# Attention scores in 128-row pieces over two half buffers, and the router's front moved among the attention steps

### What does this kernel compute?

```python
x = x + _layernorm(attn(_layernorm(x), w_qkv, w_out))
x = x + _layernorm(ffn(_layernorm(x), ...))

# attn, per head and window c
scores = jnp.einsum('bhcqd,bhckd->bhcqk', qc, kcat) / HD ** 0.5
scores = jnp.where(mask[None, None], scores, -jnp.inf)
attn = jax.nn.softmax(scores, axis=-1)
out = jnp.einsum('bhcqk,bhckd->bhcqd', attn, vcat)
...
# ffn
t = x * jax.lax.rsqrt(mean(x * x) + EPS) * norm_scale
logits = t @ gate_w + gate_b
top_v, top_i = jax.lax.top_k(logits, 2)
probs = jax.nn.softmax(top_v, axis=-1)
for each expert: h = _swiglu(t @ w1 + b1); y = h @ w2 + b2; acc += w[:, e] * y
return x + acc
```

### Which lines change?

- Score pieces (`q`): psS is two halves of 512 columns that take turns. A piece is the previous window's 512 keys or up to 512 keys of the own window, so a step from the second window on has 16 pieces and not 8. A piece waits for the maximum of the piece two turns earlier. The matmul reads 128 partitions and not 64; the added rows of the query are zeroed first (`zero`), those of the key are ones.
- Router's front: for the first 12 token tiles the statistics, the normalized rows, the transposes in fp32 and the logits are entries of ORDER, spread over the steps (`xstat` ... `xq`, `t2`, `qT`, `gate`, `ge`). x1 is taken from where it lies in SBUF; xres is gone.
- The last four tiles have a pipeline of their own after the last step, each with two PSUM banks of its own.
- The residual add is one VectorE operation; the mean is folded in by GpSimd (`xprep`), for the last four tiles by ScalarE.
- The expert weights' SBUF places are put over wqk, wvb, t1fm, qaug and kaug, and their first loads start when those are last read.
- wqk is loaded ahead of wvb; the first memsets write pairs as fp32; the first step's order is other.

```diff
+dt, nt = 0.92 / pieces(g), ...
+for i in range(pieces(g)):
+    add(g + 0.03 + dt * i, "q", g, i)
...
 elif what == "q":      # TensorE
-    e.wait_ge(mx_ok, 8 * g + n)
-    if c > 0:
-        e.matmul(psS[:, 0:512], q, kaug[0:64, h0:h0 + W], start=True, stop=True)
-    e.matmul(psS[:, 512:512 + 128 * (qt + 1)], q, kaug[0:64, h1:h1 + 128 * (qt + 1)], ...)
-    e.matmul(psS[:, 512 + 128 * qt:512 + 128 * (qt + 1)], idb[:, :], mqb[:, :], ...)
+    if (g, n) in FREE:
+        by, count = FREE[g, n]
+        e.wait_ge(mx_ok if by == "max" else hlc_ok, count)
+    if own:
+        e.matmul(psS[:, b0:b0 + 128 * (qt + 1)], q, kaug[:, h0:h0 + 128 * (qt + 1)], start=True, stop=False)
+        e.matmul(psS[:, b0 + 128 * qt:b0 + 128 * (qt + 1)], idb[:, :], mqb[:, :], ...)
+    else:
+        e.matmul(psS[:, b0:b0 + 512], q, kaug[:, h0:h0 + W], start=True, stop=True)
...
 elif what == "q":      # VectorE
-    e.tensor_reduce(mxv[...], psS[:, klo:512 + 128 * (n % 4 + 1)], AX.X, OP.max)
+    e.tensor_reduce(mxv[:, m:m + 1], psS[:, b0:b0 + w], AX.X, OP.max).then_inc(mx_ok, 1)
...
+elif what == "qT":     # TensorE, also gate
+    for kc in range(4):
+        tr = e.transpose(psP[1][:, kc * 128:(kc + 1) * 128], qb[...], idf[:, :])
...
-    e.tensor_scalar(tmpa[:, :], tmpa[:, :], ost[:, 12:13], ost[:, 15:16], OP.subtract, OP.mult)
-    e.tensor_tensor(x, x, tmpa[:, :], OP.add).then_inc(x1_ok, 1)
+    e.scalar_tensor_tensor(xbuf(tt), o, ost[...15:16], xbuf(tt), OP.mult, OP.add).then_inc(x1_ok, 1)
...
+elif what == "early" and a[0] == 0:
+    e.wait_ge(wbf_st[0], 32)
+    e.wait_ge(kp_mm, C * KC)
+    for u in range(NP):
+        e.dma_start(out=wupa[u][:, :], in_=wub_d[u * 128:(u + 1) * 128, :]).then_inc(up_in[u], 16)
+    e.wait_ge(v_mm, C * KC)
+    for j in range(NP):
+        e.dma_start(out=wdn[j][:, :], in_=wdb_d[j * 128:(j + 1) * 128, :]).then_inc(dn_in[j], 16)
...
-for cc in range(C):
-    e.dma_start(out=xres[...], in_=x1_d[cc * W:(cc + 1) * W, :]...).then_inc(x1r_in[cc], 16)
-e.dma_start(out=nsb[:, :], in_=ns_d[0:1, :].broadcast_to([128, D])).then_inc(ns_in, 16)
...
-for tt in range(NT):   # TensorE, second stage
-    for kc in range(KC):
-        tr = e.transpose(psU[tt % 2][:, kc * 128:(kc + 1) * 128], qb[tt % 2][...], idf[:, :])
-    if tt >= 1:
-        pe_gate(e, tt - 1)
```

More of the change, by code:

```diff
@@ L42, with pieces, piece @@
     KCUM.append(KCUM[-1] + units(_g))
+def pieces(g):
+    return 16 if g >= KC else 8
+PCUM = [0]
+for _g in range(C * KC):
+    PCUM.append(PCUM[-1] + pieces(_g))
+def piece(g, n):
+    return (n // 2, n % 2) if g >= KC else (n, 1)
 def key_tile(g, n):
@@ L63, in norm, with out_half, gating @@
     def norm(t, c, j):
[L64 to L67, removed]
+        add(t - 2.2, "xl", c, j)
+        add(t - 0.6, "lnstat", c, j)
+        add(t - 0.5, "lnrstd", c, j)
+        add(t - 0.35, "lnapply", c, j)
+        add(t, "t1T", c, j)
+        add(t + 0.06, "t1evict", c, j)
+    def out_half(t, c, j, h):
+        group(t, t + 0.2, "o", c, j, h)
+        add(t + 0.21, "oevict", c, j, h)
+    def gating(t, c, j, h):
+        add(t, "qT", c, j, h)
+        add(t + 0.03, "qTe", c, j, h)
+        add(t + 0.13, "gate", c, j, h)
+        add(t + 0.17, "ge", c, j, h)
     for j in range(4):
@@ L72, in schedule @@
         add(-15.9 + j, "lnrstd", 0, j)
[L73 to L82, removed]
+        add(-14.95 + j, "lnapply", 0, j)
+        add(-14.9 + j, "t1T", 0, j)
+        add(-13.94 + j, "t1evict", 0, j)
+    group(-8, -7, "qp", 0)
+    add(-6.9, "qevict", 0)
+    group(-6, -5.2, "v", 0, 0, 0)
+    add(-5.1, "vevict", 0, 0, 0)
+    group(-4, -3, "kp", 0)
+    add(-2.9, "kevict", 0)
+    group(-2, -1.2, "v", 0, 0, 1)
+    add(-1.1, "vevict", 0, 0, 1)
     for g in range(C * KC + 2):
@@ L86, in schedule @@
         if not last:
[L87 to L91, removed]
+            dt, nt = 0.92 / pieces(g), 0.92 / pieces(min(g + 1, C * KC - 1))
+            for i in range(pieces(g)):
+                add(g + 0.03 + dt * i, "q", g, i)
+            add(g + 1.0, "shift", g)
+            add(g + 1.03 + 1.5 * nt, "shiftT", g)
+            add(g + 1.03 + 2.5 * nt, "shiftcopy", g)
         if g > 1:
@@ L100, in schedule @@
                     add(t + 0.24, "ao", g - 2, 2 * n // nu)
[L101 to L105, removed]
+        if g + 1 < C * KC:
+            add(g - 0.1, "zero", g + 1)
+            group(g, g + 0.3, "qp", g + 1)
+            add(g + 0.31, "qevict", g + 1)
+            group(g + 0.48, g + 0.78, "kp", g + 1)
+            add(g + 0.79, "kevict", g + 1)
         vi = g + 2
[L107 to L110, removed]
@@ L111, in schedule @@
         if vi < C * KC:
[L112 to L134, removed]
+            group(g + 0.02, g + 0.22, "v", vi // 8, vi // 4 % 2, vi % 4)
+            add(g + 0.23, "vevict", vi // 8, vi // 4 % 2, vi % 4)
+    for c in range(1, C):
+        for j in range(4):
+            norm(KC * (c - 1) + 2 * j + 0.35, c, j)
@@ new lines, in schedule @@
+    for c in range(1, C):
+        for j in range(4):
+            g = KC * c + 2 + 2 * j
+            halves, t, gates = (g + 0.27, g + 1.27), g + 1.5, (g + 2.55, g + 3.55)
+            if c == C - 1 and j == 2:
+                halves, t, gates = (g + 0.02, g + 0.27), g + 0.5, (g + 1.8, g + 2.05)
+            elif c == C - 1 and j == 3:
+                halves, t, gates = (g - 0.98, g - 0.73), g - 0.5, (g + 0.55, g + 1.3)
+            for h in range(2):
+                out_half(halves[h], c - 1, j, h)
+                gating(gates[h], c - 1, j, h)
+            residual(add, t, c - 1, j)
@@ L135, in schedule @@
+    add(C * KC - 1, "early", 0)
+    add(C * KC + 2, "early", 1)
     return [what for _, _, what in sorted(out)]
 def residual(add, t, c, j):
[L139 to L143, removed]
-ORDER = schedule()
+    add(t - 1.0, "xr", c, j)
+    add(t + 0.05, "ostat", c, j)
+    add(t + 0.12, "orstd", c, j)
+    add(t + 0.16, "xprep", c, j)
+    add(t + 0.34, "oadd", c, j)
+    add(t + 0.36, "x1s", c, j)
@@ new lines, in residual, with score_banks @@
+    add(t + 0.40, "xstat", c, j)
+    add(t + 0.46, "xrstd", c, j)
+    add(t + 0.54, "xscale", c, j)
+    add(t + 0.60, "xsinv", c, j)
+    add(t + 0.62, "xn", c, j)
+    add(t + 0.64, "xns", c, j)
+    add(t + 0.68, "xss", c, j)
+    add(t + 0.69, "xq", c, j)
+    add(t + 0.84, "t2", c, j)
+    add(t + 0.86, "t2s", c, j)
+ORDER = schedule()
+def score_banks():
+    turn, free = {}, {}
+    k, done = 0, {}
+    for what, *a in ORDER:
+        if what == "q":
+            key, done[k] = (a[0], a[1]), ("max", PCUM[a[0]] + a[1] + 1)
+        elif what == "shiftT":
+            key, done[k] = (a[0], "T"), ("copy", a[0] + 1)
+        else:
+            continue
+        turn[key] = k % 2
+        if k >= 2:
+            free[key] = done[k - 2]
+        k += 1
+    return turn, free
@@ L149, in build_nc @@
+TURN, FREE = score_banks()
 def build_nc():
@@ new lines, in at @@
+    def at(n, sh, dt, off):
+        return nc.alloc_sbuf_tensor_at(n, sh, dt, offset=off)
+    base = nc.lookup_mloc(wqk.name).addr
+    assert base == nc.lookup_mloc(mark.name).addr + 32
+    wupa = [at(f"wupa{u}", [128, UW], BF16, base + u * 2 * UW) for u in range(NP)]
+    dn0 = base + NP * 2 * UW
+    wdn = [at(f"wdn{j}", [128, 2 * DW], BF16, dn0 + j * 4 * DW) for j in range(NP)]
+    home = dn0 + NP * 4 * DW
+    wupc = at("wupc", [128, 2 * NP * UW], BF16, home)
+    spare = home + NP * 2 * UW
@@ L253, in sp_attn @@
         e.dma_start(out=gbt[:, :], in_=gb_d[:, :]).then_inc(par_in, 16)
+        e.dma_start(out=nsb[:, :], in_=ns_d[0:1, :].broadcast_to([128, D])).then_inc(ns_in, 16)
         for what, *a in ORDER:
@@ L319, in pool_attn @@
                         max_dma_last_dim=8192).then_inc(wbf_st[i], 16)
+        for what, *a in ORDER:
+            if what == "xprep":
+                c, j = a
+                tt = 4 * c + j
+                m = ost[:, tt % 4 * 18 + 17:tt % 4 * 18 + 18]
+                e.wait_ge(oinv, tt + 1)
+                e.wait_ge(*x_here(tt))
+                e.tensor_scalar(xbuf(tt), xbuf(tt), m, None, OP.add).then_inc(xp_ok, 1)
+            elif what == "early" and a[0] == 0:
[6 more added lines that the diff above has]
+                    e.dma_start(out=wdn[j][:, :], in_=wdb_d[j * 128:(j + 1) * 128, :]).then_inc(dn_in[j], 16)
+            elif what == "early":
+                e.wait_ge(k_mm, KCUM[C * KC])
+                for j in range(NP):
+                    e.dma_start(out=wupc[:, j * UW:(j + 1) * UW], in_=wuc_d[j * 128:(j + 1) * 128, :],
+                                max_dma_last_dim=8192).then_inc(up_in[NP + j], 16)
     def dve_attn(e):
@@ L418, in dve_attn @@
[L418 to L423 removed]
+                dve_oadd(e, 4 * c + j, otmp(4 * c + j))
+            elif what == "xstat":
+                c, j = a
+                dve_xstat(e, 4 * c + j)
+            elif what == "xscale":
+                c, j = a
+                dve_xscale(e, 4 * c + j)
+            elif what == "xss":
+                c, j = a
```

(148 more changed lines are left out.)

402 lines of the change are left out of this document (196 added, 206 removed).

### Where does the old version spend its time?

One profiled execution on the slowest core, in us unless ns is written; L12 is line 12 of the kernel. 1 busy time (PEld: TensorE's weight loads), 2 busy tenths in 40 slices (PEclk: granted clock), 3 DMA queues, 4 the chain that ended last, 5 costly groups with the idle time before them and its releaser, 6 DMA issues.

```text
span 2089.0 us, 27950 instructions; the slowest of 8 cores (2031.3 to 2089.0 us)
## 1 busy us (share of the span) xinstructions
PE 1576.7 (75%) x8019; PEld 746.5 (36%) x8168; DVE 1198.9 (57%) x1721; ACT 721.4 (35%) x1295; POOL 572.1 (27%) x481
## 2 busy tenths in 40 slices
PE   0577688878888876029499999979999849899930
PEld 0233233323333322029344444434444424444410
DVE  6345566556655552243566657646666626666747
ACT  0144355555555545025033223222222212233323
POOL 3000000000000000000145646545455516555525
PEclk9999999999999979555599999989999979999975
DMA  9999999999999901863554594797494897821384
GB/s 167 123 131 118 114 143 144 123 125 139 141 118 125 130 21 51 202 225 152 167 105 72 136 228 77 216 326 184 94 277 83 252 309 150 284 35 32 52 289 198
DMA packets 100496, 316.43 MB, mean 151 GB/s; under 512 B 40896, under 2 KB 47040, under 8 KB 92544
## 3 DMA queue, kind: packets, MB, share of 16 engines
q0 software_dynamic: 78352, 242.63, 62.9%
q1 hardware_dynamic: 22000, 72.01, 10.5%
HBM read 960.27 MB, written 116.92 MB: 516 GB/s over the span
## 4 chain that ended last, share of the span: by engine, by line
PE 51%; DMA 16%; DVE 13%; issue 7%; DVEq 6%; POOL 3%; ACT 2%; another core or an unknown queue 1%; ACTq 1%; SPq 0%; POOLq 0%
PE psU L911 17%; DMA wupa<-wub,dni 10%; PE psY L932 8%; DVE mxv L379 6%; PE psP L511 4%; PE psS L559 3%; PE psT L581 2%; PE psV L879 2%; PE psO L600 2%; PE psS L560 2%; PE psS L562 2%; PE psP L540 2%; DVEq L1252 2%; DMA xres<-x 2%; DMA wdn<-wdb,dni 2%
## 5 line engine op out<-in xcount | busy, mean ns | idle before, releaser
L911 PE MATMUL psU<-wupa,xfm 128*128 128x512 bf16 x1221 | 299.9, 400 | 72.5 <-DMA wupa<-wub,dni 69.1
L379 DVE TENSOR_REDUCE mxv<-psS 128x1 f32<-128x768 f32 (+7 forms) x256 | 228.2, 892 | 195.7 <-PE psS L562 194.4
L474 ACT ACTIVATE attnT<-psT 128x512 bf16<-128x512 f32 x448 | 221.9, 507 | 302.9 <-PE psT L584 133.1
L969 ACT ACTIVATE gt<-gt 128x512 f32<-128x512 f32 x156 | 98.3, 630 | 610.5 <-DVE gt L1225 610.5
L932 PE MATMUL psY<-wdn,hf 128*128 128x512 bf16 x1220 | 291.8, 380 | 9.2 <-DMA wdn<-wdb,dni 5.8
L911 PE MATMUL psU<-wupc,xfm 128*128 128x512 bf16 x1211 | 278.2, 379 | 1.9
L1225 DVE TENSOR_TENSOR gt<-psU,b1bc 128x512 f32<-128x512 f32 x156 | 107.8, 691 | 273.8 <-PE psU L911 271.8
L1269 DVE COPY wupc<-wupc 128x8192 bf16 x76 | 174.6, 2297 | 63.4 <-DMA wupc<-wuc,sti 36.9
L911 PEld LDWEIGHTS psU<-wupa,xfm 128*128 128x128 bf16 x1248 | 123.7, 102 | 218.9 <-issue 102.2
L511 PE MATMUL psP<-t1fm,wqk 128*128 128x512 bf16 x500 | 180.1, 399 | 25.9 <-DVE kaug L373 22.4
L778 POOL DMA_DIRECT2D wupc<-wuc x2 | 1.5, 769 | 700.7 <-DMA x<-xre 700.7
(11 more groups left out here) (232 smaller groups left out, 2170.2 us busy)
## 6 DMA issues: line engine op xcount, KB each, us to landing
wub<-wua POOLq DMA_DIRECT2D x8, 4096.0 KB, 377.3
wdb<-wdn POOLq DMA_DIRECT2D x8, 4096.0 KB, 413.8
xln<-x SPq DMA_DIRECT2D x16, 512.0 KB, 14.8
xre<-x SPq DMA_DIRECT2D x16, 512.0 KB, 14.2
x<-xre SPq DMA_DIRECT2D x16, 512.0 KB, 13.2
xres<-x SPq DMA_DIRECT2D x4, 2048.0 KB, 45.1
zt<-xnr SPq DMA_DIRECT2D x16, 512.0 KB, 2.7
x1b<-x SPq DMA_DIRECT2D x16, 512.0 KB, 12.7
```

The costliest lines, as they stand in the source:

```text
L379: e.tensor_reduce(mxv[:, 8 * (g % 2) + n:8 * (g % 2) + n + 1], psS[:, klo:512 + 128 * (n % 4 + 1)], AX.X, OP.max).then_inc(mx_ok, 1)
L474: e.activation(attnT[:, (u % NA) * W + qs:(u % NA + 1) * W], psT[u % 2][:, qs:512], AF.Exp).then_inc(p_ok, 1)
L911: mm = e.matmul(psU[n % 2][:, g * 512:(g + 1) * 512], xfm[b % 2][:, kc * B:(kc + 1) * B], w[:, w0 + kc * 1024 + g * 512:w0 + kc * 1024 + ( ...
```

### What were the times without the change?

| what | value |
|---|---|
| time, median of 3 (lowest, highest) | 2095.79 us (2077.41, 2125.13) |
| time of the profiled execution; its span on the slowest core | 2091.01 us; 2089.0 us |
| busy PE, DVE, ACT, POOL | 1576.7, 1198.9, 721.4, 572.1 us |
| 300 to 450 us: PE, DVE, ACT busy; clock; DMA share | 122.27, 91.84, 78.31 us of 150; 0.94; 1.01 |
| 800 to 850 us: PE, DVE busy; clock; DMA share | 24.08, 16.82 us of 50; 0.79; 0.18 |
| 850 to 900 us: PE, DVE busy; clock; DMA share | 0.00, 9.69 us of 50; 0.50; 1.01 |
| 940 to 960 us: PE, DVE, ACT busy; clock | 20.00, 7.53, 11.04 us of 20; 0.50 |
| 950 to 1500 us: PE, DVE busy; clock; DMA share | 490.03, 336.06 us of 550; 0.89; 0.61 |

### Did it help?

The edit saved 6.9% of the run time.

The kernel became faster: 0.931 of the time before, 95% interval 0.920 to 0.942. The changed kernel took 1938.5 and 1947.2 us, against 2077.4, 2084.7 and 2095.8 us before; two more of its executions (2008.8 and 2114.8 us, which pull the median of its four to 1978.0 us) had one die at a lower clock and are left out of the comparison, as is one of 2125.1 us before.

What follows compares the result with a forecast made beforehand. TensorE was taken to set the attention's pace, and a chain bound by no engine the 187 us before the ranking. The sum was 2096 - 150 - 40 = about 1905 us, 8 times in 10 within 1855 to 1960.

Steps and rivals of the forecast that it cites:

- the net of the attention: Attention: fewer waits for maxima, less added reductions and the router's 12 tiles on VectorE and TensorE; net gain 35 us.
- the start: Kernel's beginning: the first memsets' shortening was claimed to be worth a few more us.
- the experts' stretch: Expert blocks after the ranking: claimed unchanged, with their first weights come by then; no gain counted.
- The stretch between attention and ranking: Output projection of the last four tiles to last logits: 187 us becomes some 35 to 40, about 150 us gained.
- The wait for maxima: Attention: two halves remove most of TensorE's 83 us wait for row maxima; 192 more reductions cost VectorE 31 us.
- The way to the other side: Attention: delayed evictions and busier TensorE's lower clock add 110 us or more, to about 2060; within 2% 0.04, slower 0.01.

### Why was the prediction right or wrong?

The forecast was 1905 us, within 1855 to 1960, and clearly faster. The kernel took 1938.5 and 1947.2 us, 0.931 of the time before (interval 0.920 to 0.942). The direction and the main cause were right; one step, the net of the attention, went the other way by 77 us, and two terms were mis-sized. That the time still fell within the range is in part luck: the start and the experts' stretch gave some 38 us that were not forecast and made up for half of that miss.

The lengths below are differences of medians over the eight cores of one profiled execution each.

**The stretch between attention and ranking: right, 15 us too generous.** From the attention's last product to the start of the ranking the prediction read 187 us, and expected 35 to 40 us in the new form, so 150 us of gain. Measured were 187.9 and 52.4 us, so 135.5 us. That is the main cause of the outcome, as large as the whole gain of the median core (2062.9 to 1927.7 us, 135 us). With the reload of x1 put back alone, 27 us of it were lost; with the first expert weights' loads put back beside the reload, 30 us more; the remaining 78 us are, by difference, the router's work of 12 tiles out of the line and the pipelined last four. The prediction gave the early weight loads no part of it ("their first weights will have come by then"); with the reload in place they were worth as much as the reload itself, since the same 8 MB load takes 26 us by itself and ended a wait of 55 us beside 8 MB of weights. What they are worth without a reload wasn't measured. The term was mis-sized in the tail: the four tiles still pass VectorE and ScalarE one after another, and TensorE waited 6.50 and 5.90 us for VectorE's rows ahead of the first two tiles' transposes; the half clock of the gates had been counted.

**The wait for maxima: right.** Two rotating halves were said to remove most of 83 us of TensorE's waits for VectorE's row maxima, less 31 us for 192 more reductions. The halves alone, put into the kernel before, brought these waits down to 13.6 us and shortened the attention from 738.6 to 705.0 us; making each piece of the changed kernel wait for the maximum of the piece just before it lengthened the attention from 780.7 to 832.5 us. The 192 more reductions took VectorE 24 us in all, not 31.

**The net of the attention: the step that failed.** "Net I expect 35 us from the attention" came out as 42 us lost (738.6 to 780.7 us). The halves gave their 34 us; the rest of the change, with the router's front and its transfers, then cost 76 us (705.0 to 780.7). The prediction charged the router's 12 tiles to VectorE and TensorE, as busy time, and found room. It didn't charge their transfers. A 512 KB store of normalized rows and the 512 KB load of x for the next window now stand in SyncE's queue right ahead of the 2 KB copies that bring a step's shifts to the query rows, and the shifts themselves come later in the step than before. With the DMA engines at a share of 1.00, mostly from the weights' conversion, a copy issued third reached its use 22 us later, and TensorE waited five times for 6 us, 31 us in all. With the copies moved ahead of the two transfers, and nothing else changed, the wait was 1.6 us and the attention 743.6 us: this one order cost 37 us. The router's arithmetic on TensorE was nearly free as long as that wait stood: three quarters of its transposes, gates and the copies between them left out moved the attention by 2 to 6 us, and TensorE waited for maxima instead (42.4 us, not 27.3). The cause of the other 39 us (743.6 against 705.0) stays open. What the traces show is that TensorE waited 39.1 us for ScalarE's exponentials with the copies first and 6.5 us with the halves alone; which of the moved pieces delays them wasn't isolated. On the queue, the Trainium skill, "DMA: Bandwidth & Descriptors", section "Queues, rings and completion order", says that SyncE's transfers have a row of their own and that each DMA engine takes the descriptors of a row in order. The trace agrees: the copies came 22 us after an issue behind 1 MB, and in time when issued ahead of it.

**The way to the other side: its first half happened.** The prediction named late evictions, and a busier TensorE at a lower clock, as what could eat the gain. The attention did grow, and TensorE's wait for the exponentials went from 17.1 to 34.0 us. The granted clock did fall, to 0.86 and 0.89 between 300 and 600 us, but TensorE wasn't busier there (116.3 of 150 us from 300 us on, 122.3 before), and the clock followed the waits: with the waits for the copies gone it was 0.91 and 0.94, with more work done in the same time (from 300 to 450 us TensorE was busy 125.9 us, and 116.3 us in the changed kernel). Here the busier TensorE had the higher clock. On this the Trainium skill, "TensorE: Matmul & The Clock Gate", "Part 1: The HAM clock gate", says that the half rate is the default and activity lifts it. The pair of kernels above agrees. One row doesn't fit so simply: before the change, from 940 to 960 us, TensorE was busy 20.00 of 20 us with the router's transposes and gates and was granted 0.50 all the while.

**The start: right way, too small.** The shorter memsets were taken as "worth a few more" us; with them and the new order of the first steps the gain was 31.7 us at the first score (76.4 to 44.7 us). On VectorE's way to the first tile one memset fell from 10.3 to 5.2 us and another of 10.3 us is gone, and TensorE's first wait ended at 20.7 us and not at 45.1. How the 32 us divide between the memsets and the order wasn't tested.

The sum then is: start -32, attention +42, the stretch from attention to ranking -136, ranking +1, experts' stretch -11. The last isn't explained by any part of the change and lies within what that stretch varies by (1007 to 1026 us among eight kernels with the same experts' code).

### What carries over to other kernels?

Work that is moved from a serial stretch in among the steps of a busy one can be paid for in the queues: list the transfers it brings and look at what small, urgent copy now stands behind them; a few entries' order can cost more than the arithmetic (37 us here, against 2 to 6 us for three quarters of the moved transposes and gates). When a load on the critical path looks slow, ask what shares the DMA engines with it: here the neighbours cost the load's wait as much again (26 us alone, 55 us beside them). And test a part alone in the old kernel, because only that told here that the halves had worked (34 us) and the loss lay elsewhere; the overlap undone in the new kernel (52 us) is another quantity, as it keeps the 192 more reductions.

### What did the runs show of the hardware?

- A memset on VectorE took the same 10298 ns for 2 partitions and for 64, at 12288 bf16 elements each, and 5178 ns for the 6144 fp32 words of the same 64 rows. So it is the elements in a row that cost, and pairs written as one fp32 word halve it; for ones, too, by a word that holds 1.0 twice. The Trainium skill, "VectorE: DVE Perf Modes", section "Zero memsets can be issued as uint32 (trn2)", states one cycle an element whatever the type; the two durations agree.
- A gate matmul in fp32 with only 8 columns took 256 ns in the attention, and its weight load 192 ns, where a bf16 weight load took 98 ns.
- The router's fp32 transposes and gates ran at half clock, 1.2 GHz, although the records show TensorE busy throughout: 0.50 from 940 to 960 us before, with 20.00 of 20 us busy, after a stretch without work (850 to 900 us, also 0.50). Moved among the steps, the same transposes and gates ran at the clock of their surroundings, 0.86 to 0.92: a transpose took 273 ns and not 421, a gate matmul 256 ns and not 361 (medians). So moving them also took them off the half clock.
